# A Mamba-2 block followed by a routed mixture of experts: W_in asked for at once in seven pieces, parameters on three semaphores, and the last sums over choices taken two chunks at a time

## The edit

At the start SyncE waits for nothing before it asks for the weights. W_in comes in seven pieces, each on its own semaphore, in an order that has the columns of dt and of x first, and the second chunk of x stands between them. The parameters are on three semaphores: six small loads into rows and dhead, three spread over the partitions (the heads' own), and the two halves of b_out. The zeroing of `xd` is divided: VectorE does one half before its first statistics, GpSimd the other once the first chunk is normed. At the end `combine` takes two chunks, waits for the loads of both, and alternates between them, so that a multiply-add waits for the last but one before it and not for the last. The places of `gated` between the sums move accordingly.

```diff
@@ Chain
     def then(self, ins):
+        self.until(self.mark(ins))
+
+    def mark(self, ins):
         self.k += 1
         ins.then_inc(self.sem, 1)
-        self.eng.wait_ge(self.sem, self.k)
+        return self.k
+
+    def until(self, k):
+        self.eng.wait_ge(self.sem, k)
@@ SyncE, first stage
-            load_x(0)
-            load_x(1)
-            sp.wait_ge(vec_in, 16 * VECS)
-
-            for (first, last), done in (((B0, PROJ), bcdt_in), ((Z0, X0), wz_in), ((X0, B0), wx_in)):
+            def load_w(first, last, done):
                 sp.dma_start(win[:, :, first:last], W_in[:, first:last].rearrange("(k p) c -> p k c", p=P))\
                     .then_inc(done, 16)
+
+            def load_wx(g):
+                load_w(X0 + GROUP[g] * P, X0 + GROUP[g + 1] * P, wx_in[g])
+
+            def load_wz(j):
+                load_w(Z0 + 512 * j, Z0 + 512 * j + 512, wz_in[j])
+
+            load_x(0)
+            load_w(DT0, PROJ, wdt_in)
+            load_wx(2)
+            load_wx(0)
+            load_wz(1)
+            load_x(1)
+            load_wx(1)
+            load_w(B0, DT0, wbc_in)
+            load_wz(0)
             sp.dma_start(wout[:, :, :], W_out.rearrange("(k p) h -> p k h", p=P)).then_inc(wout_in, 16)
@@ GpSimd, norm_root(n) and residual(n)
                     if n == 0:
-                        nc.gpsimd.memset(xd[:, :, :, :], 0.0).then_inc(xd_zero, 1)
+                        wait(xn_rd, 1)
+                        nc.gpsimd.memset(xd[:, 1, :, :], 0.0).then_inc(xd_zero, 1)
                         nc.gpsimd.memset(zeros[:, :], 0.0).then_inc(zero_set, 1)
...
-                    wait(vec_in, 16 * VECS)
+                    wait(bo_in, 16 * 2)
@@ ScalarE
...
+            vec(rows[0:40, :], conv_w.rearrange("j a (t p) -> (j a t) p", p=P), rows_in)
+            vec(rows[40:50, :], b_in[X0:DT0].rearrange("(t p) -> t p", p=P), rows_in)
...
+            vec(dhead[:, :], D_param.rearrange("(t j) -> t j", j=TH), rows_in)
+            spread(neg_a[:, :], A_log, heads_in)
+            spread(bdt[:, :], b_in[DT0:PROJ], heads_in)
+            spread(poly[:, :], dt_bias, heads_in)
+            spread(bo[:, 0:256], b_out[0:256], bo_in)
+            spread(bo[:, 256:512], b_out[256:512], bo_in)
+            act.wait_ge(heads_in, 16 * 3)
@@ VectorE, parameters() and the start
-                dve.wait_ge(vec_in, 16 * VECS)
+                dve.wait_ge(rows_in, 16 * 6)
...
                 dve.wait_ge(vset, 1)
+                dve.wait_ge(heads_in, 16 * 3)
                 nc.vector.tensor_tensor(bdt[:, :], bdt[:, :], poly[:, :], ALU.add)
...
-                dve.wait_ge(xd_zero, 1)
+                dve.wait_ge(xd_zero, 2)
...
+            nc.vector.memset(xd[:, 0, :, :], 0.0).then_inc(xd_zero, 1)
             stats(0)
             normed(0)
             parameters()
@@ TensorE: rows_in (6 loads) in place of vec_in; project_dt, _bc, _z(j), _x(g) wait for wdt_in, wbc_in, wz_in[j], wx_in[g]
@@ VectorE, second stage
-            def combine(i):
-                c, mine = ORDER[i], base_row(i)
-                on.wait_ge(base_ld[i // 4], 16 * 4)
-                on.wait_ge(got_ld[i % 4], 16 * (i // 4 + 1))
+            def combine(*rows):
+
+                at = {}
+                for i in rows:
+                    on.wait_ge(base_ld[i // 4], 16 * 4)
+                    on.wait_ge(got_ld[i % 4], 16 * (i // 4 + 1))
                 for k in range(TOPK):
-                    ins = nc.vector.scalar_tensor_tensor(out=mine, in0=got(i)[:, k * HID:(k + 1) * HID],
-                                                         scalar=wk[:, c, k:k + 1], in1=mine, op0=ALU.mult, op1=ALU.add)
-                    if k < TOPK - 1 or c >= EARLY:
-                        own.then(ins)
-                if c >= EARLY:
-                    on.wait_ge(dn_ps, c + 1)
-                    ins = nc.vector.tensor_tensor(mine, bank[down_bank(c)][:, :], mine, ALU.add)
-                ins.then_inc(comb_rd, 1)
+                    for i in rows:
+                        c, mine = ORDER[i], base_row(i)
+                        if k > 0:
+                            own.until(at[i])
+                        ins = nc.vector.scalar_tensor_tensor(out=mine, in0=got(i)[:, k * HID:(k + 1) * HID],
+                                                             scalar=wk[:, c, k:k + 1], in1=mine, op0=ALU.mult, op1=ALU.add)
+                        if k < TOPK - 1:
+                            at[i] = own.mark(ins)
+                        elif c < EARLY:
+                            ins.then_inc(comb_rd, 1)
+                        else:
+                            own.then(ins)
+                            on.wait_ge(dn_ps, c + 1)
+                            nc.vector.tensor_tensor(mine, bank[down_bank(c)][:, :], mine, ALU.add).then_inc(comb_rd, 1)
 
             gated(10)
-            combine(0)
-            combine(1)
+            combine(0, 1)
             gated(11)
-            combine(2)
-            combine(3)
-            combine(4)
+            combine(2, 3)
             gated(12)
-            combine(5)
-            combine(6)
-            combine(7)
+            combine(4, 5)
             gated(13)
-            combine(8)
-            combine(9)
-            combine(10)
+            combine(6, 7)
             gated(14)
-            combine(11)
-            combine(12)
+            combine(8, 9)
+            combine(10, 11)
             gated(15)
-            combine(13)
-            combine(14)
-            combine(15)
+            combine(12, 13)
+            combine(14, 15)
```

More of the change, by code:

```diff
@@ L118 @@
 Z_ROW, D0 = 68, ROWS
-VECS = 11
 class Early(NamedTuple):
@@ L292, in mamba_stage @@
         x2o = sb("x2o", [P, 2, HID])
-        bcdt_in = sem("bcdt_in"); wz_in = sem("wz_in"); wx_in = sem("wx_in")
-        wout_in = sem("wout_in"); vec_in = sem("vec_in"); zero_st = sem("zero_st"); zero_set = sem("zero_set"); early_ld = sem("early_ld")
+        wdt_in = sem("wdt_in"); wbc_in = sem("wbc_in"); wz_in = sems("wz_in", 2); wx_in = sems("wx_in", XG)
+        wout_in = sem("wout_in"); rows_in = sem("rows_in"); heads_in = sem("heads_in"); bo_in = sem("bo_in"); zero_st = sem("zero_st"); zero_set = sem("zero_set"); early_ld = sem("early_ld")
         e_stat = sem("e_stat"); e_var = sem("e_var"); e_add = sem("e_add"); e_root = sem("e_root"); e_xn = sem("e_xn")
@@ L524, in _, with vec, spread @@
             segs = {}
[L526 to L543, removed]
+            def vec(dst, src, done):
+                act.dma_start(dst, src).then_inc(done, 16)
+            def spread(dst, src, done):
+                vec(dst, src.rearrange("(a n) -> a n", a=1).to_broadcast([P, src.shape[0]]), done)
+            vec(rows[0:40, :], conv_w.rearrange("j a (t p) -> (j a t) p", p=P), rows_in)
+            vec(rows[40:50, :], b_in[X0:DT0].rearrange("(t p) -> t p", p=P), rows_in)
+            vec(rows[50:60, :], conv_b.rearrange("(t p) -> t p", p=P), rows_in)
+            vec(rows[60:68, :], norm_w.rearrange("(t p) -> t p", p=P), rows_in)
+            vec(rows[Z_ROW:Z_ROW + KI, :], b_in[Z0:X0].rearrange("(t p) -> t p", p=P), rows_in)
+            vec(dhead[:, :], D_param.rearrange("(t j) -> t j", j=TH), rows_in)
[5 more added lines that the diff above has]
+            act.wait_ge(heads_in, 16 * 3)
             nc.scalar.activation(neg_a[:, :], neg_a[:, :], ACT.Exp).then_inc(aset, 1)
@@ L1052, in _ @@
             pe.wait_ge(consts, 4)
-            pe.wait_ge(vec_in, 16 * VECS)
+            pe.wait_ge(rows_in, 16 * 6)
             nc.tensor.transpose(bank[0][:, 0:ROWS], rows[:, :], ident[0:ROWS, 0:ROWS])
@@ L1071, in project_dt @@
                     wait(xnT_rd, n + 1)
-                    wait(bcdt_in, 16)
+                    wait(wdt_in, 16)
                     wait(off_ev[0], carries(n - 3))
@@ L1093, in project_bc @@
                     wait(xnT_rd, n + 1)
-                    wait(bcdt_in, 16)
+                    wait(wbc_in, 16)
                     wait(z_ev[1], n + 1)
@@ L1103, in project_z @@
                     wait(xnT_rd, n + 1)
-                    wait(wz_in, 16)
+                    wait(wz_in[j], 16)
                     if j == 0:
@@ L1116, in project_x @@
                     wait(xnT_rd, n + 1)
-                    wait(wx_in, 16)
+                    wait(wx_in[g], 16)
                     if g == 0:
```

## What the kernel has to compute

```python
x = L0_attn_x                                    # (4, 512, 512)
x = x + mamba(layernorm(x), ...)
x = x + ffn(layernorm(x), ...)

def mamba(x, W_in, b_in, conv_w, conv_b, A_log, dt_bias, D_param, norm_w, W_out, b_out):
    zxbcdt = x @ W_in + b_in                     # W_in: 512 x 2368 = z 1024, x 1024, B 128, C 128, dt 64
    z, xBC, dt = ...                             # cut at 1024 and 2304
    xBC = silu(causal_conv4(xBC, conv_w) + conv_b)
    x_ssm, b_mat, c_mat = ...                    # 64 heads of 16
    y = _ssd(x_ssm, dt, -exp(A_log), b_mat, c_mat, D_param, dt_bias)
    y = y * silu(z)
    y = y * rsqrt(mean(y * y) + EPS) * norm_w
    return y @ W_out + b_out                     # W_out: 1024 x 512

def ffn(x, ...):                                 # 32 experts, each token sent to 4 of them, 128 places an expert
    topk_idx, topk_w = gate(x, gate_w, gate_bias)
    out = moe(x, topk_idx, topk_w, w1, w2, w3)   # sum over the 4 choices k of topk_w[k] * expert_k(x)
    shared = silu(x @ shared_gate) * (x @ shared_up) @ shared_down
    return out + shared
```

## Where the time went without the edit

| | |
|---|---|
| Time, median of 3 runs | 1046.2 us (1044.15 to 1050.19) |
| The profiled execution's own time | 1043.96 us |
| Its span in the trace | 1042.2 us |
| TensorE busy | 977.3 us (94%) |
| VectorE busy | 770.7 us (74%) |
| ScalarE busy | 567.1 us (54%) |
| GpSimd busy | 242.4 us (23%) |
| Mean DMA rate | 218 GB/s |

### One profiled run, no edit

One profiled execution on the slowest core, in us unless ns is written; L12 is line 12 of the kernel. 1 busy time (PEld: TensorE's weight loads), 2 busy tenths in 40 slices (PEclk: granted clock), 3 DMA queues, 4 the chain that ended last, 5 costly groups with the idle time before them and its releaser, 6 DMA issues. The chain is left out here.

```text
span 1042.2 us, 23426 instructions
## 1 busy us (share of the span) xinstructions
PE 977.3 (94%) x9050; PEld 812.1 (78%) x9050; DVE 770.7 (74%) x1945; ACT 567.1 (54%) x1454; POOL 242.4 (23%) x214
## 2 busy tenths in 40 slices
PE   2987999999999999999999877898999999999995
PEld 2986878878888888788788546887878888888873
DVE  4799999999999999999999973886512222222498
ACT  0398797899779888788987941111002232222000
POOL 3022113122312221231223211376711111111000
PEclk9999999999999999999999988998999999999998
DMA  7825535645563466456354726834358999965596
GB/s 271 314 80 192 213 135 185 244 158 192 184 245 116 168 236 210 154 185 244 148 189 181 211 87 247 327 146 146 125 210 299 363 351 353 360 218 201 222 373 225
DMA packets 89593, 226.86 MB, mean 218 GB/s; under 512 B 12162, under 2 KB 27086, under 8 KB 78986
## 3 DMA queue, kind: packets, MB, share of 16 engines
q1 hardware_dynamic: 80944, 211.66, 56.7%
q0 software_dynamic: 7680, 13.31, 3.4%
q10 hardware_dynamic: 858, 0.40, 0.1%
HBM read 174.81 MB, written 62.65 MB: 228 GB/s over the span
## 5 line engine op out<-in xcount | busy, mean ns | idle before, releaser
L581 ACT ACTIVATE L<-L,cum_s 128x128 f32<-128x128 f32 x1024 | 310.8, 394 | 13.2 <-DMA L<-cum_rows 13.2
L1085 PE MATMUL bank<-xnT,win 128*128 128x131 f32 (+1 forms) x2304 | 275.0, 278 | 8.5 <-DMA win<-in_L_attn_W_in 7.5
L1085 PEld LDWEIGHTS bank<-xnT,win 128*128 128x128 f32 x2304 | 267.5, 193 | 14.0 <-DMA win<-in_L_attn_W_in 7.7
L591 ACT ACTIVATE L<-L 128x2048 f32<-128x2048 f32 x64 | 121.9, 1905 | 0.1
L1225 PE MATMUL bank<-wout,y 128*128 128x512 f32 x256 | 117.2, 601 | 1.9 <-DVE y L893 1.9
L741 DVE SCALAR_TENSOR_TENSOR cvx<-bank,hw,cvx 128x128 f32<-128x128 f32 x384 | 112.6, 345 | 5.1
L1898 DVE SCALAR_TENSOR_TENSOR tg<-tg,bank 128x256 f32<-128x256 f32 x32 | 13.5, 421 | 136.5 <-ACT tg L1673 136.5
L775 DVE TENSOR_TENSOR L<-L,cbm 128x2048 f32<-128x2048 f32 x48 | 110.2, 2297 | 2.8 <-ACT L L591 2.8
L497 POOL TENSOR_TENSOR L<-L,cbm 128x2048 f32<-128x2048 f32 x16 | 74.2, 4635 | 99.2 <-ACT L L591 99.2
L1225 PEld LDWEIGHTS bank<-wout,y 128*128 128x128 f32 x256 | 47.7, 192 | 54.8 <-issue 52.5
L1181 PE MATMUL bank<-L,xd 128*32 128x128 f32 x2048 | 81.2, 277 | 0.0
(11 more groups left out here) (250 smaller groups left out, 1573.6 us busy)
## 6 DMA issues: line engine op xcount, KB each, us to landing
L<-cum_rows SPq DMA_DIRECT2D x64, 1024.0 KB, 6.8
made_rows<-zeros SPq DMA_DIRECT2D x16, 1024.0 KB, 6.6
w1s<-in_L_ffn_w SPq DMA_DIRECT2D x32, 512.0 KB, 4.8
w3s<-in_L_ffn_w SPq DMA_DIRECT2D x32, 512.0 KB, 6.4
w2s<-in_L_ffn_w SPq DMA_DIRECT2D x32, 512.0 KB, 7.2
w1s<-made_rows SPq DMA_DIRECT2D x16, 1024.0 KB, 7.8
slot_rows<-zeros SPq DMA_DIRECT2D x16, 520.0 KB, 3.8
win<-slot_rows SPq DMA_DIRECT2D x32, 260.0 KB, 5.3
```

The costliest lines, as they stand in the source:

```text
L581: ins = nc.scalar.activation(row, row, ACT.Relu, scale=-1.0, bias=cum_s[:, n % 2, q * PH + h:q * PH + h + 1])
L591: nc.scalar.activation(L[:, q, :, :], L[:, q, :, :], ACT.Exp, scale=-1.0).then_inc(l_rd[q], 1)
L1085: ins = nc.tensor.matmul(into[:, t * wide:(t + 1) * wide], win[:, k, c0 + t * P:c0 + (t + 1) * P], xnT[:, n % 2, k, HALO - halo:HALO + P], ...
```

## On the chip

Run time went down by 0.6%.

The changed kernel takes 1039.84 us (median of 5 runs, 1038.32 to 1041.68) against 1046.2 before. The ratio is 0.994, with a 95% interval of 0.9921 to 0.996: 6.4 us or 0.6% faster, where 10.5 us were forecast. The predicted 1035.7 us is 4.1 us too low, and the measured time lies inside the range.

The account below looks back on a forecast made before the run. The prediction took late W_in, then the first chunk's path, to bound the start, and gapless VectorE the end. Head 10 us and tail 0.5 us saved: 1046.2 - 10 - 0.5 = 1035.7 us, range 1031 to 1041.

Parts of the forecast that it names:

- TensorE is almost without a gap behind this point: First stage, from 23.56 us: what is won before that point should reach the stage's end and the kernel's end.
- The start: Head of the kernel: first x projection at 12 to 13 us, 11 us earlier; 10 us saved after transfers take back 1.
- if the small loads are not held up by W_in's traffic: Start: condition for handling the parameters at about 7 us, ahead of the first x projection at 12 to 13 us.
- The 1 us that the transfers were to take back: Before the first L rows: about 9 MB at some 400 GB/s, 23 us, may take back 1 us of the head.
- The last part: Sums at the kernel's end, where VectorE has no gap: about 0.5 us saved, at most 3.
- The interleaving: Sums at the end: 0.78 us a step becomes 0.67 where two chunks meet; 48 steps at 0.12 us, 5.7 us saved.
- The wait of the first pair for its second load: Start of the sums: the first pair also waits for 1 MB at 416 GB/s, costing 2.5 us.
- The two stores that close the kernel: End of the kernel: a cost set against the saving in the sums, with no size of its own given.
- about 8 us to land: Later pairs in the sums: slots free a pair at a time; 2.5 MB take about 8 us, pair and gated about 7.
- the case named for a failure: Both ends: head gives only 3 us, pairs' loads cost the tail 4, 1047 us; chances same 0.08, slower 0.02.

## Looking back

### Why the prediction was right in direction and range, and 4 us too low

**The gain is the start's, by asking for W_in early and in the order of use.** Before, the first x projection began at 23.56 us, because the x columns were the last of W_in, and W_in was asked for only at 8.95. After the change it begins at 15.55. Asked for at once but in the three old pieces, it begins at 20.08, after a wait of 3.13 us for W_in: the early request is worth 3.5 us and the seven pieces with their order 4.5, each good to about 1 us. The argument that TensorE is almost without a gap behind this point, so that the gain is kept, was right: the first stage ended at 602.84 before and at 594.39 after.

**The start was forecast at 10 us and gave 8.** The prediction put the projection at 12 to 13 us, "if the small loads are not held up by W_in's traffic". That condition failed. ScalarE waited until 12.89 us for the last of three loads of 32 KB, which before were all in by 8.9 us although the two halves of b_out were waited for as well. The forecast had them in its way only for the parameters; in the program ScalarE's wait for them also stands ahead of its copy of the first turned chunk, which was ready to be copied at 8.3 us. Whether the wait could simply stand behind the copy was not tried. Changing the order among the small loads did not help: with those three issued first, the six others were late, at 11.8 us, and the time stayed at 1039.91 us. It is the traffic: with W_in asked for only when the nine small loads were in, they were in at 6.9 us and the projection began at 11.73.

**The 1 us that the transfers were to take back did not show in the changed kernel.** The prediction had 9 MB to move before the first L rows, and let that take back 1 us of the start. In the changed kernel it took back nothing: from the first x projection to the end of the first stage it was 578.8 us, and 579.3 before. But in the run where the projection began at 11.73 it cost all of the further 3.8 us: ScalarE waited 4.16 us for the first L rows, and the first stage ended at 595.81, 1.4 us later than in the changed kernel. That run asked for W_in 5.8 us later, so how much an earlier first projection would lose with W_in asked for at once stays open; the transfers behind W_in are the next limit.

**The last part was forecast at 0.5 us saved and lost 2.9: the waits behind the first pair were priced too low.** The interleaving saves 5.7 us of VectorE's time (59.4 us of sums before, 53.7 after without idle time), as forecast. The wait of the first pair for its second load cost 2.4 us, forecast 2.5. The two stores that close the kernel cost nothing more than before: from the last sum to the end of the span it is 2.4 us in both. That leaves 2.7 us in the forecast for all other waits, and they measured 6.2: 2.1 us for the loads of later pairs, and 4.1 us at gated(14).

The forecast knew the first kind, that a pair frees its slots together, asks for 2 MB at once, and has one pair and one gated step of VectorE to wait for them, and put it at "about 8 us to land" where about 7 are to fill. Its 8 us for 2.5 MB are the 7.8 us of the row for single loads of 1 MB, so the row does not give the figure; it was near all the same, as the later pairs that waited started 7.4 to 8.0 us after their second request. It did not see that the transfers had no room either. Before, the transfer engines were busy for 0.95 to 1.01 of every 10 us between 980 and 1030 us, that is as full as VectorE; in the changed kernel the shares are 0.90 to 0.96 between 980 and 1010 and then this row (engines' busy time, TensorE clock 1.00, DMA share 0.64, GB/s):

```profile
1010.00:1020.00 10.00, 8.98 (x69) 7.96 (x68) 9.97 (x16) 0.60 (x1) 0.00 (x0) 1.00 0.64 224
```

The transfers stand idle for a third of it because no slot is free, and the next pair then waits for its loads.

The second kind, at gated(14), is a loop that the prediction did not see: TensorE's next down products wait for a bank until the sum of chunk 10 is done. That sum now shares its time with another and has gated(12) ahead of it, and is done 27.0 us after the first request where it was 22.2. TensorE is idle for 2.12 us, and gated(14) waits for what TensorE does after these products. 1.7 of the 4.1 us are not of the order of the sums but of this execution's clock: the products took 5.37 us at a mean granted clock of 0.83, and in the three other kernels with the same order, where they took 3.67 us, only 2.3 us of wait at gated(14) are left and the stretch from the first request to the end is 67.9 to 68.0 us. So of the 2.9 us lost, 1.1 to 1.2 stand in all four traces with these pairs in this order.

Removing the stall alone did not help: with gated(14) one pair later it was gone, the waits for loads grew from 2.1 to 6.7 us, and the stretch was 70.3 us. The loads stand right behind it. With half the bytes in each load as well, the stretch fell to 62.3 us and no pair but the first waited for loads. With the start changed and the sums left as they were, the stretch was 66.7 us, as in the kernel before (66.8), and the kernel took 1038.02 us (ratio 0.9913, 0.988 to 0.9945); its interval overlaps that of the changed kernel, so that the loss rests on the stretches of single traces (66.7 and 66.8 us one chunk at a time, 67.9 to 70.3 in five kernels with pairs and whole loads) and is not shown by the times. More than four slots, or slots that come free one by one, were not tried.

**The rest is spread between executions.** Between the end of the first stage and the first request of rows the program is the same in all kernels, and the stretch took from 372.6 to 376.4 us. The changed kernel's median gain of 6.4 us and its trace's 4.8 us differ by no more than that. What makes this stretch vary was not looked into. The total came inside the range because the range was wide: both ends gave less than forecast, nothing made up for it, and the case named for a failure, a last part that costs 4 us, was met for the larger part.

### What to carry to other kernels

When an engine waits for the last piece of a large load at the start, order the pieces by first use as well as asking earlier: here the pieces and their order gave at least as much as the earlier request (4.5 and 3.5 us). Look also whether an engine waits for a small load ahead of work that does not use it; moving such a wait was not tried here. Then look at what shares the transfer engines with the large load, both the small loads beside it and the first store and load queued behind it; each can be the next limit. Interleaving two chains of work hides an engine's wait on itself, but it also doubles what must have arrived before the first operation and frees buffers two at a time: where the transfers are busy throughout, as they were here before the change with 331 to 416 GB/s, what the engine saves is paid back in waits for loads.

### What the runs showed of the hardware that was not expected

- A multiply-add of 128x512 that waits on a semaphore for the one just before it starts 0.78 us after it, one that doesn't 0.66 to 0.67 (eight in 6.13 us with six such waits, eight in 5.39 with none). The Trainium skill, "VectorE: DVE Perf Modes", section "The DRAIN you can't avoid", says of eight copies that a semaphore after each costs nothing extra; for these multiply-adds the trace differs, 0.12 us for each wait on the one just before, and the measurement decides.
- A tensor_scalar of 128x512 took 5.89 us beside a GpSimd memset of 5.21 us, and 0.55 us without it. The Trainium skill, "SBUF — State Buffer", section "Who interferes with whom", states that a VectorE instruction in a mode that uses two ports, which it lists as possible for tensor_scalar, and a GpSimd instruction block each other whole: whoever is first holds the shared port pair for its whole instruction. The trace agrees: the tensor_scalar ended 0.75 us after the memset did. In the changed kernel the divided memset fell where VectorE waited anyway. Where VectorE did not wait, with W_in asked for only after the small loads, the half memset (6.46 to 9.13 us) held two small tensor_scalars up, 1.84 us for one of 128x8 that takes 0.16 us in the changed kernel:

```profile
7.31 1.84 DVE L963 TENSOR_SCALAR hzb<-cols 128x8 f32<-128x8 f32 x1
```

  With the memset whole, the changed kernel's wait until 12.89 us would by these numbers have hidden most of the cost; that was not tried.
- Three loads of 32 KB took 6.8, 7.3 and 8.6 us to land beside W_in's traffic. The Trainium skill, "DMA: Bandwidth & Descriptors", section "Queues, rings and completion order", has each transfer engine serve its queues in turn, a packet at a time. That the loads of ScalarE's queue, issued at 3.3 to 4.3 us, are in by 12.9 us, while W_in's last pieces, asked for before 8.4 us, take a median of 9.6 to 12.6 us to land, agrees with it; what one turn costs no run here shows.
- After 2.12 us without work TensorE's eight products of 128x512 took 5.37 us, with a mean granted clock of 0.83 between 990 and 1000 us, that is part of it at 1.2 and not 2.4 GHz; with the heads' loads issued first the same eight came after 1.67 us without work and took 3.67 us, at 1.00 in that stretch. The 1.7 us more came back as a wait of VectorE of 1.75 us.
